# Attention stage of a vision tower: alternating score buffers, sines in step 5, reciprocals in quarters, unused transpositions in TensorE's waits

## The edit

The units ahead of the first step (0 to 9) use `scores` and the upper half of `scoresT` in turn, and each waits for the unit two before it. The sines move from before step 9 to before step 4 (the fifth step), and six more units are issued in that step; after it the units run six ahead. The exps of the sizes, the rounds, the maxima's transpositions and the normalisations move with them. Quads 0 to 2 are normalised in quarters of 128 columns instead of at once, quad 0's quarters each after one unit. `keep_warm` adds transpositions of the identity whose result nothing reads: three after each of units 0 to 7, 14 before the first step, two times 5 near the last projections and 4 ahead of the tap products (52 in all).

```diff
-    SINES_BEFORE, SIZES_BEFORE = 9, (4, 15, 15)
+    SINES_BEFORE, SIZES_BEFORE = 4, (3, 11, 12)
+    BURST = 6
+    MAXIMA_AT = {3: 1, 7: 2, 11: 3}
+    PIECES = 4
...
+        def unit_buffer(u):
+            return scoresT[:, 2:4, :] if u < LAG and u % 2 else scores[:, 0:2, :]
+
+        def units_before(n):
+            return min(UNITS, LAG + 2 * n + (BURST if n > SINES_BEFORE else 0))
...
-            def normalise(g):
+            def normalise(g, piece, of):
                 dve.wait_ge(heads_full, g + 1)
...
+                cols = slice(piece * S // of, (piece + 1) * S // of)
+                after(dve.reciprocal(rall[:, cols], heads[:, g % 2, cols]))
...
-            ROUNDS_BEFORE = (8, 10, 14, 18)
+            first_piece = LAG + 2 * (SINES_BEFORE + 1)
+            ROUNDS_BEFORE = (8, 9, 12, 16)
...
+                if first_piece <= u < first_piece + PIECES:
+                    normalise(0, u - first_piece, PIECES)
+            for g in (1, 2):
+                for piece in range(PIECES):
+                    normalise(g, piece, PIECES)
...
             def unit(u):
                 p, t = u // NJ, u % NJ
-                if u > 0:
+                if u == 1:
+                    pe.wait_ge(lo_done, TILES)
+                elif 1 < u <= LAG:
+                    pe.wait_ge(score_free, u - 1)
+                elif u > LAG:
                     pe.wait_ge(score_free, u)
...
-                    mm = pe.matmul(scores[:, j, :], qstack[rows, p, t * P:(t + 1) * P],
+                    mm = pe.matmul(unit_buffer(u)[:, j, :], qstack[rows, p, t * P:(t + 1) * P],
...
+            def keep_warm(count):
+                for _ in range(count):
+                    pe.transpose(scoresT[:, 0, 0:P], ident[:, :], ident[:, :])
+
             for i in range(LAG):
                 unit(i)
+                if i == 0:
+                    pe.wait_ge(lo_done, 1)
+                if i < 2 * NJ:
+                    keep_warm(3)
                 if i == 2 * NJ:
                     maxima_of(0)
+            keep_warm(14)
             for n in range(STEPS):
-                i = LAG + 2 * n
+                i = units_before(n)
...
+                if n == SINES_BEFORE:
+                    for u in range(i + 2, i + 2 + BURST):
+                        unit(u)
...
             for half in range(2):
-                pe.wait_ge(normed, 3 + half + 1)
+                keep_warm(5)
+                pe.wait_ge(normed, 3 * PIECES + half + 1)
                 project_out(3, (2 * half, 2 * half + 1)).then_inc(out_full, 1)
+            pe.wait_ge(scoreT_free, 4 * STEPS)
+            keep_warm(4)
```

More of the change, by code:

```diff
@@ L636, in _ @@
                 exps(n, 0)
-                if i % 8 == 0 and i <= UNITS:
-                    shift_rows(i // 8 - 1)
+                if n in MAXIMA_AT:
+                    shift_rows(MAXIMA_AT[n])
                 exps(n, 1)
@@ L676, in _ @@
-            NORMS_AFTER = {8 * g + 8 + LAG: g for g in range(QUADS - 1)}
-            ROUNDS_BEFORE = (8, 10, 14, 18)
-            for u in range(8 * QUADS + LAG):
+                cols = slice(piece * S // of, (piece + 1) * S // of)
+                after(dve.reciprocal(rall[:, cols], heads[:, g % 2, cols]))
+                after(dve.stream_shuffle(rsum[:, cols], rall[:, cols], mask=[HD + r % HD for r in range(2 * HD)]))
+                dve.tensor_tensor(valsT[:, g, cols], heads[:, g % 2, cols], rsum[:, cols], ALU.mult)\
+                   .then_inc(normed, 1)
@@ L679, in _ @@
+            first_piece = LAG + 2 * (SINES_BEFORE + 1)
+            ROUNDS_BEFORE = (8, 9, 12, 16)
+            for u in range(UNITS):
                 if u in ROUNDS_BEFORE:
                     tables.vector_round(dve, ROUNDS_BEFORE.index(u))
[L681 to L685, removed]
@@ L686, in _ @@
-                if u in NORMS_AFTER:
-                    normalise(NORMS_AFTER[u])
-            normalise(QUADS - 1)
+                p, t = u // NJ, u % NJ
+                dve.wait_ge(score_full, u + 1)
+                dve.tensor_reduce(maxima[:, t, 2 * p:2 * p + 2], unit_buffer(u), AXX, ALU.max).then_inc(score_free, 1)
+                if first_piece <= u < first_piece + PIECES:
[3 more added lines that the diff above has]
+                    normalise(g, piece, PIECES)
@@ L689, in _ @@
+            for piece in range(2):
+                normalise(QUADS - 1, piece, 2)
             dve.wait_ge(late_in, 2 * 16)
@@ L742, in maxima_of @@
                 else:
-                    pe.wait_ge(normed, g - 1)
+                    pe.wait_ge(normed, PIECES * (g - 1))
                 for t in range(NJ):
@@ L754, in scoresT_of @@
                     at = 4 * n + i
-                    if at < 4:
+                    if at < 2:
                         pe.wait_ge(lo_done, at + 1)
+                    elif at < 4:
+                        pe.wait_ge(score_free, LAG)
                     else:
@@ L792, in _ @@
                     values(n - 1, 0)
-                if i % 8 == 0 and i <= UNITS:
-                    maxima_of(i // 8 - 1)
+                if n in MAXIMA_AT:
+                    maxima_of(MAXIMA_AT[n])
                 scoresT_of(n, 1)
@@ L799, in _ @@
                     values(n - 1, 1)
-                if i == UNITS + 6:
+                if n == SINES_BEFORE:
+                    for u in range(i + 2, i + 2 + BURST):
+                        unit(u)
+                if n == STEPS - 2:
                     pe.wait_ge(late_in, 2 * 16)
-                    pe.wait_ge(normed, 2)
+                    pe.wait_ge(normed, 2 * PIECES)
                     pe.wait_ge(score_free, UNITS)
@@ L807, in _ @@
                 values(STEPS - 1, half)
-            pe.wait_ge(normed, 3)
+            pe.wait_ge(normed, 3 * PIECES)
             project_out(2, range(NJ))
             for half in range(2):
-                pe.wait_ge(normed, 3 + half + 1)
+                keep_warm(5)
+                pe.wait_ge(normed, 3 * PIECES + half + 1)
                 project_out(3, (2 * half, 2 * half + 1)).then_inc(out_full, 1)
+            pe.wait_ge(scoreT_free, 4 * STEPS)
+            keep_warm(4)
             for n in range(tables.ROUNDS):
```

## What the kernel has to compute

```python
qkv = jnp.einsum('bysd,ed->byse', x, w_qkv) + b_qkv
qkv = qkv.reshape(B, S, NUM_HEADS, 3 * HEAD_DIM).transpose(0, 2, 1, 3)      # 16 heads of 16
q, k, v = jnp.split(qkv, 3, axis=-1)
logits = jnp.einsum('bhqd,bhkd->bhqk', q, k) / math.sqrt(HEAD_DIM)
attn = jax.nn.softmax(logits, axis=-1)
vals = jnp.einsum('bhqk,bhkd->bhqd', attn, v)
...
l = jnp.arange(L_len)                                                       # the filter, later in the tower
vand = jnp.exp(dtA[..., None] * l)
K = 2.0 * jnp.einsum('hn,hnl->hl', Cw, vand).real
```

## The kernel as it stood

| what | before |
| --- | --- |
| median of 3 runs | 583.28 us (581.33 to 584.77) |
| the profiled execution: its own time, and the span of its slowest core (0) | 584.2 us, 582.2 us |
| spans of the cores | 566.2 to 582.2 us |
| mean granted clock of the slowest core | 0.849 |
| busy share of TensorE, VectorE, ScalarE, GpSimd | 82%, 59%, 43%, 26% |
| TensorE's wait for a maximum before a unit, 28 to 165 us | 27.0 us, 14 times |
| VectorE's 32 row maxima | 39.1 us, 1223 ns each |
| ScalarE's 64 exps | 34.1 us busy |

### Profiler output for the unedited kernel

One profiled execution on the slowest core, in us unless ns is written; L12 is line 12 of the kernel. 1 busy time (PEld: TensorE's weight loads), 2 busy tenths in 40 slices (PEclk: granted clock), 3 DMA queues, 4 the chain that ended last, 5 costly groups with the idle time before them and its releaser, 6 DMA issues. The chain is left out here.

```text
span 582.2 us, 8531 instructions; the slowest of 8 cores (566.2 to 582.2 us)
## 1 busy us (share of the span) xinstructions
PE 478.1 (82%) x3330; PEld 351.8 (60%) x3330; DVE 341.3 (59%) x703; ACT 252.9 (43%) x407; POOL 148.8 (26%) x95
## 2 busy tenths in 40 slices
PE   6736866696939998798698999865999999999787
PEld 4312222243937776586687988754788888887532
DVE  0757675434558879464867343583385666666920
ACT  1443626882047876226233342212645555453042
POOL 3276580599021521001001010161101010200400
PEclk9955755588558999788898999988989999999969
DMA  4577100000051034803020000200343521300001
GB/s 123 166 204 188 67 1 1 0 2 2 1 180 21 5 78 74 218 6 75 12 67 1 2 2 1 100 1 11 144 142 98 168 86 50 59 0 1 1 0 36
DMA packets 28377, 34.84 MB, mean 60 GB/s; under 512 B 13559, under 2 KB 20642, under 8 KB 27826
## 3 DMA queue, kind: packets, MB, share of 16 engines
q1 hardware_dynamic: 27970, 33.72, 21.4%
q10 hardware_dynamic: 368, 0.59, 0.4%
HBM read 29.41 MB, written 4.46 MB: 58 GB/s over the span
## 5 line engine op out<-in xcount | busy, mean ns | idle before, releaser
L684 DVE TENSOR_REDUCE maxima<-scores 128x2 f32<-128x1024 f32 x32 | 39.1, 1223 | 29.5 <-PE scores L734 29.5
L625 ACT ACTIVATE probs<-scoresT 128x512 f32<-128x512 f32 x64 | 34.1, 597 | 29.3 <-PE scoresT L759 27.9
L734 PE MATMUL scores<-kstack,qstack 48*128 48x512 f32 x64 | 22.2, 677 | 27.4 <-DVE maxima L684 27.0
L1188 POOL TENSOR_TENSOR ro<-osum,minus_half 128x8 f32<-128x8 f32 x4 | 7.5, 1872 | 137.5 <-DVE osum L1639 137.5
L2245 ACT ACTIVATE up<-m_ups,b 128x512 f32<-128x512 f32 (+1 forms) x27 | 18.5, 685 | 46.7 <-PE m_ups L2445 46.7
L2352 DVE SCALAR_TENSOR_TENSOR pre<-m_ups,b,up 128x512 f32<-128x512 f32 (+1 forms) x27 | 20.1, 743 | 30.4 <-ACT up L2245 30.1
L734 PEld LDWEIGHTS scores<-kstack,qstack 48*128 48x128 f32 x64 | 9.0, 274 | 36.3 <-DVE maxima L684 34.6
L759 PE MATMUL scoresT<-qstack,kstack 49*128 49x512 f32 x64 | 22.1, 673 | 9.5 <-DMA qstack<-negmax 5.8
L769 PE MATMUL heads<-probs,vones 128*32 128x256 f32 x256 | 29.8, 537 | 0.0
L1224 ACT ACTIVATE qkvg<-g_front 128x512 f32<-128x512 f32 x32 | 18.5, 594 | 21.7 <-PE g_front L1781 14.2
L2439 PE MATMUL m_ups<-m_XT_hi,vg_hi 128*128 128x512 f32 (+1 forms) x60 | 25.4, 424 | 2.6 <-DVE pre L2352 1.8
(11 more groups left out here) (383 smaller groups left out, 1322.0 us busy)
## 6 DMA issues: line engine op xcount, KB each, us to landing
qkvg<-in_w SPq DMA_DIRECT2D x9, 704.0 KB, 4.1
late<-g_blocks SPq DMA_DIRECT2D x4, 1024.0 KB
w<-in_w2a SPq DMA_DIRECT2D x9, 256.0 KB
staged<-qk_hi SPq DMA_DIRECT2D x8, 256.0 KB, 5.2
staged<-qk_lo SPq DMA_DIRECT2D x4, 256.0 KB, 5.5
room<-in_Wk SPq DMA_DIRECT2D x1, 1024.0 KB, 9.7
room<-in_Wq SPq DMA_DIRECT2D x1, 1024.0 KB, 11.7
room<-in_Wv SPq DMA_DIRECT2D x1, 1024.0 KB, 7.2
```

The source lines that it names most:

```text
L625: act.activation(probs[:, n % RING, i, :], scoresT[:, i, :], ACT.Exp, scale=0.25)\
L684: dve.tensor_reduce(maxima[:, t, 2 * p:2 * p + 2], scores[:, 0:2, :], AXX, ALU.max).then_inc(score_free, 1)
L734: mm = pe.matmul(scores[:, j, :], qstack[rows, p, t * P:(t + 1) * P], kstack[rows, p, :], start=True, stop=True)
```

## Timing with the edit

The edit saved 0.69% of the run time.

| what | before | after |
| --- | --- | --- |
| median of 12 runs | 582.67 us (581.18 to 584.77) | 578.21 us (575.41 to 582.45) |
| ratio to before | 1 | 0.9931, 95% interval 0.9908 to 0.9953 |
| span of the slowest core, profiled execution | 582.2 us (core 0) | 576.4 us (core 5) |
| first `scoresT` to first tap product, median of 8 cores | 95.9 us | 90.8 us |
| end of the tap products, median of 8 cores and the latest | 155.4 and 160.6 us | 150.2 and 153.4 us |

The kernel became 4.5 us faster, where 24 us were forecast. The page after shows that VectorE's work is the same and only stands elsewhere: 1222 ns for a maximum (five more of the 32 read `scoresT`), and 14.9 us for 14 reciprocals, where five took 13.6 us.

The account below looks back on a forecast made before the run. The prediction took the early units' one-buffer chain, then GpSimd's chain behind the late sines, as the bounds, with attention setting the end after the change. It summed 6 + 10 + 8 = 24 us to 559 us, range 548 to 574 us.

Parts of the forecast that it names:

- The end of the stage is set by GpSimd's chain, which moved sines will end near 113 us.: End of the attention stage: GpSimd's 37 us end near 113 us, not 145.92 us; attention then sets the end, near 120 us.
- 6 us from the first units.: Units before the first step: alternating buffers save 0.89 us on each of seven, about 6 us, if rows arrive by then.
- About 10 us of waits given back in the sines' step.: Attention steps: six extra units fill the sines' wait and quarter reciprocals let later maxima through, about 10 us of waits.
- 8 us from the higher clock.: TensorE in the attention stage: higher clock through half of the steps and in part of the products, 8 us.
- the gain without any help from the clock: Whole kernel, case without any clock gain: some 10 us faster, near 573 us.

## Afterwards

### Why the prediction was wrong

The direction was right and the size was not: 24 us were forecast (559 us, at most 574 us) and 4.5 us came (582.67 to 578.21 us). Below, a "unit" is one query tile of a pair of heads (two blocks of scores on TensorE, their row maxima on VectorE), and a "step" one key tile of two pairs (scores again, exps on ScalarE, products with the values).

**What brought the measured gain.** VectorE divides the heads by their sums in four portions ("quads"). In the kernel before, it normalised a whole quad in 4.8 us between two score units, twice, and each time the next unit came 5.4 us late. The first time everything behind hung on that: the later steps, and with the tenth of them the sines and GpSimd's chain. The second time ScalarE was at the sines anyway. With the normalisation in quarters (and two units later), and nothing else of the change, the kernel took 0.9947 of the time before (0.9903 to 0.999); with the whole change 0.9931. In that kernel TensorE's waits for maxima fell by some 9 us, but the wait behind the sines grew by some 6 us, and the stage from the first step to the first tap product became 3.7 us shorter (95.9 to 92.2 us). The extra units beside the sines reach the same in another way, since the first whole normalisation then stands beside the sines too, and the second behind the last unit: with them and whole normalisations it was 0.9942. Had the two gains added up, the whole change would have come to about 0.989, below its interval (0.9908 to 0.9953), though each of the two shares is itself uncertain by 0.003 to 0.004.

**"The end of the stage is set by GpSimd's chain, which moved sines will end near 113 us."** GpSimd takes 37 us for the tables of the filter from the end of the sines on, and was forecast to be done near 113 us. It was done at 123.65 us, as the sines ended at 81.04 us, and GpSimd began only at 84.57 us, behind small operations of its own, and waited 2.2 us for ScalarE once. That was early enough, but worth little: before, on four cores the last projection ended 3.4 to 3.5 us ahead of the tap products (142.56 against 146.03 us on core 0), and on the other four, one of the latest among them, they met within 0.4 us. No more than that could come without a shorter attention. The attention, forecast to end near 120 us, ended at 134 to 141 us. And it needed no moved sines: with the sines back in the tenth step, no extra units, and the second quad's quarters each behind one score unit, the kernel took 0.9923 of the time before (0.9895 to 0.9951), as fast as the changed one, and GpSimd ended at 139.37 us. With the sines in the fifth step instead, and still no extra units, it took 0.9978 (0.995 to 1.0006).

**"6 us from the first units."** Two buffers in turn were to let the units ahead of the first step follow each other faster. They did (1.56 us each instead of 2.12 us), but the first step began at 50.08 us against 49.87 us. The first quad's maxima, two transfers of 4 KB, were now issued 3.7 us earlier, while the 1,536 KB of the second half's rows were under way, and took 6.9 us instead of 3.0 us. (These are core 5 after and core 0 before; over the eight cores the median start of the first step is 46.8 us before and 47.2 us after.) With that load issued behind them they took 2.7 us, and the first step began 4 us earlier; of this, 2.68 us went in a wait for the maximum of unit 9, which now shares a buffer with the first step's scores. The prediction named the arrival of rows as a condition, and then counted the 6 us in full. The Trainium skill, DMA: Bandwidth & Descriptors, section "Queues, rings and completion order", says that the DMA engines take turns between the queues packet by packet; that alone doesn't make a 4 KB transfer on ScalarE's queue wait for a whole load on SyncE's. Here the step began only when the DMA engines' busy share had fallen from 1.01 (47 to 48 us) to 0.06 (49 to 50 us), so the measurement decides.

**"About 10 us of waits given back in the sines' step."** TensorE's waits in the steps fell by 5.5 us, from 22.7 us (core 0 before) to 17.2 us (core 5 after); its idle time by 5.1 us in the median of the cores. Six extra score units were meant to fill TensorE's wait while ScalarE has the sines. But four of them have a quarter of a normalisation behind them and take VectorE 2.66 us each, so TensorE waited for VectorE instead, and the last of the six began 4 us after ScalarE was free. The prediction summed TensorE's gain without laying the moved work on VectorE.

**"8 us from the higher clock."** The unused transpositions were to keep TensorE at the higher clock through half of the steps. This term was the worst founded, and nothing of it came: from the first step to the last projection the mean granted clock was 0.60 to 0.66 before and 0.63 to 0.68 after, and its median over the cores about 0.64 both times. On the slowest core the transpositions raised the clock in 45 to 49 us, inside a wait, and it stood at 0.50 in the 15 us behind it. Without the 52 transpositions the kernel took 0.9948 of the time before (0.9909 to 0.9987), no telling difference from 0.9931; the tap products took 0.6 us longer. More telling: with 37.5% of the products with the values left out, 11 to 12 us of TensorE's busy time at the clock of the changed kernel, TensorE's busy time in the stage stayed at 71 to 73 us, since the clock fell (0.56 to 0.58 on the eight cores, in place of 0.63 to 0.68), and the kernel gained some 2 us, if anything (0.9898, 0.9861 to 0.9936, against 0.9931 of the time before). The sum was off by itself as well: it put the gain without any help from the clock at some 10 us, where its other two terms make 16 us.

**Main cause of the small result.** Of the three terms (6, 10 and 8 us) about half of the second came. The units' gain went into a transfer, the sines' wait into VectorE's units, and the clock didn't come. Before, TensorE was busy for 69 to 75 of the 92 to 98 us from the first step to the last projection, at a mean clock of 0.60 to 0.66, so at that clock only some 22 us of idle time were there to win, and 5 us of it were won. Medians of the eight cores show where the time went: from the first step to the last projection 93.4 us became 90.4 us; from there to the first tap product 1.9 us became 0.4 us; the tap products' 13.9 us became 12.5 us. That makes 5.9 us; the end of the tap products moved by 5.2 us on the median core and by 7.2 us on the latest, and the kernel by 4.5 us. What the later stages gave back wasn't followed. Open is also what decides when the clock rises.

### What to carry to other kernels

When work is moved to fill one engine's wait, lay it on the engine that has to take part in it too: six units beside sines of 13.4 us outlast them when four of the six cost VectorE 2.66 us. A long operation of a shared engine (here 4.8 us of normalisation) between two links of a short chain costs about its full length wherever no other engine is waited for; cut it up or put it beside a wait that is there anyway, but count the gain once. And a gain ahead of a transfer is only a gain if the transfer can use it: look at what else is in flight when it would be issued.

### What the runs showed of the hardware

- The granted clock changed with what TensorE was given. With 37.5% of the products with the values left out it stood at 0.56 to 0.58 over the stage instead of 0.63 to 0.68, and TensorE's busy time stayed at 71 to 73 us (71 to 75 us with all of them). Transpositions whose result is unused (43.15 to 45.87 us, core 5) raised it to 0.90 in 45 to 46 us and to 1.00 in 46 to 48 us, and it was back at 0.50 by 49 us, when they had been over for 3 us; without them it stood at 0.50 throughout 43 to 49 us. Shares of 0.50 and 1.00 are the two levels, 1.2 and 2.4 GHz. In 60 to 65 us and in 105 to 110 us of the changed kernel TensorE was busy for 5.00 of 5 us at 0.50. The Trainium skill, TensorE: Matmul & The Clock Gate, section "What's actually happening", tells of the same two levels and of a clock that activity releases; the trace agrees on the levels, and on the rise behind the transpositions.
- A 128 x 2048 rounding on VectorE that takes 1.22 us by itself took 4.63 us in the changed kernel, beside a GpSimd operation of 4.52 us that had begun 0.97 us earlier: it ended 1.08 us after GpSimd had (48.08 against 47.00 us). In the kernel before, where it began 3.09 us after GpSimd, it took 2.49 us and also ended 1.08 us after it (51.19 against 50.11 us). With the maxima's rows sent first it was the same: 4.64 us, ended 1.09 us after GpSimd's. The Trainium skill, SBUF — State Buffer, section "SBUF: two separate sides", says that VectorE, in a mode that uses two ports, and GpSimd share a pair of ports as an exclusive lock, and that the later one waits; these rows agree.
- Two transfers of 4 KB took 6.9 us to release TensorE with 1,536 KB in flight, and 2.7 us with the DMA engines idle (busy share 0.00 to 0.01 in 39 to 47 us).
